# Layer 0 of a graph network: where TensorE takes the first rank products of a pair

### What is the reference?

```python
def reference(x, src, dst, edge_weight, ...):       # x: 6250 x 128, 100000 edges sorted by dst
    h = jnp.maximum(_layernorm(x), 0.0)
    # two convolutions: h = relu(segment_sum((h @ W)[row] * norm[:, None], col) + b)
    x = x + _L0_gnn_ref(h, edge_index, edge_weight, L0_gnn_W1, L0_gnn_b1, L0_gnn_W2, L0_gnn_b2)
    h = jnp.maximum(_layernorm(x), 0.0)
    # w = sigmoid(relu([h[src], h[tgt]] @ W1 + b1) @ W2 + b2); agg = segment_sum(w * h[src], tgt)
    x = x + _L1_gnn_ref(h, edge_index, L1_gnn_W1, L1_gnn_b1, L1_gnn_W2, L1_gnn_b2, gamma, beta)
    return x
```

### What was edited?

TensorE's list of stages for layer 0 and 1 is put in another order, and `ranks_of((0, 1), False)` goes from lag 0 to lag 1, so it is called in part 1 of a pair with the same pair's number. It stands behind `got` and ahead of the other stages of that part. What it computes, the semaphores it waits for and VectorE's order are as they were.

```diff
                     binned = [(8, turned), (2, ranks_of((2,), True)), (4, sorts(0)), (6, sorts(1))] * (layer == 0)
-                    sweep(pe, PARTS * PAIRS, [(lag, got)] + binned + [(0, tiles), (lag + 1, scattered)]
-                          + [(0, ranks_of((0, 1), False))] * (layer == 0), PARTS)
+                    sweep(pe, PARTS * PAIRS, [(lag, got)] + [(1, ranks_of((0, 1), False))] * (layer == 0) + binned
+                          + [(0, tiles), (lag + 1, scattered)], PARTS)
```

### What does the profiler show before the change?

One profiled execution on the slowest core, in us unless ns is written; L12 is line 12 of the kernel. 1 busy time (PEld: TensorE's weight loads), 2 busy tenths in 40 slices (PEclk: granted clock), 3 DMA queues, 4 the chain that ended last, 5 costly groups with the idle time before them and its releaser, 6 DMA issues.

```text
span 2372.3 us, 62360 instructions
## 1 busy us (share of the span) xinstructions
PE 1968.3 (83%) x16750; PEld 1714.0 (72%) x16750; DVE 1608.7 (68%) x4840; ACT 987.2 (42%) x3370; POOL 1484.8 (63%) x1420
## 2 busy tenths in 40 slices
PE   3445899999899978999899887589998899889895
PEld 2223788788788868888788776477777778777775
DVE  5996776776777665565555557567676677667676
ACT  0302444445454443333333326344444444444444
POOL 0407767677677407777777740767677777777770
PEclk9685999999999989999999988799999999999998
DMA  3011322222232233333333323656666666666651
GB/s 93 0 51 48 84 76 76 80 76 76 74 81 76 65 88 93 99 92 95 93 89 97 90 57 117 168 161 167 163 167 173 167 169 165 161 165 167 172 153 58
DMA packets 233601, 257.57 MB, mean 109 GB/s; under 512 B 65120, under 2 KB 200552, under 8 KB 233448
## 3 DMA queue, kind: packets, MB, share of 16 engines
q0 software_dynamic: 53312, 128.54, 20.6%
q1 hardware_dynamic: 180136, 127.44, 19.8%
HBM read 235.29 MB, written 19.84 MB: 108 GB/s over the span
## 4 chain that ended last, share of the span: by engine, by line
PE 39%; issue 16%; POOL 15%; DMA 13%; DVE 10%; DVEq 4%; SPq 1%; ACT 1%; POOLq 0%; ACTq 0%
POOL msg L767 14%; DMA msg<-rows,picked 12%; PE bank L961 6%; PE bank L972 6%; PE bank L1063 4%; PE bank L1036 4%; PE bank L1041 3%; PE bank L952 3%; PE bank L1007 3%; PE bank L1026 3%; PE bank L1066 2%; PE bank L1080 2%; DVEq L1690 2%; DVE raw L1775 2%; PE bank L991 1%
## 5 line engine op out<-in xcount | busy, mean ns | idle before, releaser
L767 POOL DMA_INDIRECT msg<-rows,picked x1372 | 1436.3, 1047 | 604.9 <-issue 375.4
L1198 ACT ACTIVATE kept<-bank,weightS 128x128 f32<-128x128 f32 x1372 | 382.1, 373 | 646.5 <-PE bank L961 595.8
L961 PE MATMUL bank<-tables 128*128 128x128 f32 x2744 | 382.3, 292 | 17.2 <-issue 9.3
L961 PEld LDWEIGHTS bank<-tables 128*128 128x128 f32 x2744 | 342.9, 201 | 52.1 <-issue 18.4
L972 PE MATMUL bank<-tables,kept 64*128 64x128 f32 x5488 | 366.7, 281 | 14.1 <-DVE S L1753 12.7
L972 PEld LDWEIGHTS bank<-tables,kept 64*128 64x128 f32 x5488 | 324.3, 188 | 42.8 <-ACT kept L1198 18.9
L952 PE MATMUL bank<-hot,msg 128*128 128x128 f32 x1568 | 257.8, 294 | 86.5 <-DMA msg<-rows,picked 44.6
L952 PEld LDWEIGHTS bank<-hot,msg 128*128 128x128 f32 x1568 | 212.5, 198 | 126.2 <-issue 87.5
L1739 DVE TENSOR_TENSOR tables<-iota,localS 128x768 f32<-128x768 f32 x224 | 217.5, 971 | 57.3 <-PE bank L972 56.9
L1036 PE MATMUL bank<-msg,ident 128*128 128x512 f32 (+1 forms) x336 | 164.5, 572 | 99.2 <-DMA msg<-rows,picked 98.9
L1733 DVE TENSOR_SCALAR tables<-lines,partIndex 128x768 f32<-128x768 bf16 x224 | 143.6, 641 | 148.0 <-DMA lines<-lists 122.4
(11 more groups left out here) (276 smaller groups left out, 2821.3 us busy)
## 6 DMA issues: line engine op xcount, KB each, us to landing
lines<-lists SPq DMA_DIRECT2D x245, 192.0 KB
msg<-rows,picked POOLq DMA_INDIRECT x1372
bwin<-brows SPq DMA_DIRECT2D x224, 64.0 KB
rows<-tables SPq DMA_DIRECT2D x28, 448.0 KB, 3.1
kept<-places SPq DMA_DIRECT2D x84, 128.0 KB
wT<-lists SPq DMA_DIRECT2D x49, 192.0 KB
kept<-places SPq DMA_DIRECT2D x84, 96.0 KB
lines<-lists SPq DMA_DIRECT2D x35, 224.0 KB
```

Of the source, the lines that this page charges most:

```text
L767: pool.indirect_dma_start(out=msg[:, slot, 0:width], out_offset=None, in_=table[:, :], in_offset=bass.IndirectOffsetOnAxis(ap=picked[:, n, ...
L961: pe.matmul(got_bank(n, k), oneT(c % BUFS)[:, at:at + P], T[:, w, :], start=True, stop=True).then_inc(s_got, 1)
L1198: act.activation(kept[:, w % KEPT, :], got_bank(n, k), ACT.Copy, scale=weightS[:, ds(i * WINDOWS + w, 1)]).then_inc(s_evac, 1)
```

### What were the times without the change?

| what | value |
| --- | --- |
| time, median of 3 runs | 2381.64 us (2371.83 to 2390.2) |
| profiled execution | 2374.11 us, its span 2372.3 us |
| TensorE matmul busy | 1968.3 us (83%) |
| VectorE busy | 1608.7 us (68%) |
| GpSimd busy | 1484.8 us (63%) |
| ScalarE busy | 987.2 us (42%) |
| from 120 to 830 us: TensorE, VectorE, GpSimd busy | 598.38, 521.87, 458.33 of 710 us |

### What happened to the run time?

New time over old: 1.0097, so slower.

| what | before | after |
| --- | --- | --- |
| time, median of 13 runs | 2378.47 us (2371.83 to 2390.2) | 2401.09 us (2391.79 to 2413.17) |
| span of the profiled execution | 2372.3 us | 2399.1 us |
| last scan of layer 0 starts at (L1775) | 778.0 us | 802.78 us |

The change made the kernel slower: the ratio is 1.0097, with a 95% interval of 1.0077 to 1.0117, 22.6 us between the medians. The spans differ by 26.8 us, and the last scan of layer 0 already stands 24.8 us later. The store of layer 0's rows closes the account: the last of its seven issues starts at 879.9 us before and at 907.0 us after, 27.1 us later, so in these two executions nothing is lost or won behind it. The first fence is of before, the second of after; each row tells the count, the shortest, median and longest issue in ns, and the first and last start.

A forecast was written before the change was run, and what follows sets the result against it. The prediction took TensorE to set layer 0, with VectorE close behind; 0.5 us of later start plus 0.7 us of low clock made 1.2 us a pair, times 13 to 14 pairs about 16 us, so 2397 us, range 2384 to 2411.

The forecast's parts named there:

- The step that failed: Layer 0: VectorE waits about 2 us longer for the products, but its 0.80 us wait next part lets only TensorE's delay through.
- TensorE's later start: Layer 0, each pair: picks need VectorE's one-hot, so TensorE starts at 417.3 instead of 416.78, 0.5 us more idle.
- The low clock: Layer 0, after the idle stretch: picks placed first fall wholly under 1.2 GHz, losing 0 to 1.2 us a pair, 0.7 taken.
- The other side: Layer 0: dense picks shorten the slow clock stretch, giving back 1.4 us a pair against 0.5 lost, for about 2370 us.

### Why was the prediction right, and where its step was wrong?

The main cause of the loss is VectorE's wait. In the new order the first rank products lie behind the part's picks, VectorE's next instruction needs them, and it stands idle 4.2 us a pair where it stood idle 0.4. Some 1.7 us of the 3.8 went into waits that it had anyway; the other 2.1 us delayed every later step of the pair, which over the 12 pairs is 25 us. On TensorE this shows as a second wait, 2.0 us a pair for VectorE's fold where it was 1.0. The run that shows it: with only VectorE's rank step moved behind two builds of the next part, TensorE's new order kept, the kernel took 2378.18 us, against 2378.47 before and 2401.09 after. The same move in the kernel before took 2379.74 us, so the move brings nothing of its own. The granted clock is part of the way in which the wait costs time, and no run separates the two wholly: that move took 13.6 us of TensorE's waiting and also 12.0 us of its matmul time away.

- **Direction and size.** The prediction said slower, 2397 us, 2384 to 2411, and within 1% the likeliest. The time was 2401.09 us, 0.97% slower. So 16 us were forecast and 22.6 measured, inside the range. By the trace its two terms, a later start and slower matmuls, are there at about the sizes forecast; a third, 1.0 us a pair in which TensorE waits for the fold, was left out. It counted 13 to 14 pairs, and picks stand ahead of the products in 12.
- **The step that failed.** The prediction took VectorE's longer wait as covered by the 0.80 us that it waited for TensorE in the next part, and let TensorE's own delay alone pass through. The longer wait, 3.8 us a pair on the mean and not about 2, is more than all of VectorE's slack, 1.7 us. What is left delays the fold, and TensorE waits 1.0 us a pair more for that. The prediction put 2 us of extra wait beside 0.8 us of slack and didn't subtract: the step already did not close on its own numbers.
- **TensorE's later start, 0.5 us a pair.** It is there, and it is paid: 3.2 us of idle time for 2.6, 7.8 us over the 12 pairs. With VectorE's step moved on it stayed (36.4 us over 12 pairs), and over 11 pairs TensorE was 5.0 us longer without a matmul than in the kernel before. The kernel was as fast as before all the same, because the same matmuls took 5.1 us less at a granted clock of 0.97 for 0.95.
- **The low clock, 0.7 us a pair.** The mechanism is there as forecast: the 14 pick matmuls took 3.29 us on the mean over 12 pairs, for 2.90 before, and all of TensorE's matmuls 0.6 us a pair more. The one pair that the forecast was read from had 2.50 us, one of the short ones. The slow picks also stretch VectorE's wait, 3.98 us in one pair against 3.28 in one with 18 filler matmuls ahead of the picks, which then ran at full clock and started 0.84 us later. The Trainium skill, "TensorE: Matmul & The Clock Gate", Part 1, says that the throttled state is the default and activity releases it; the trace agrees, for with TensorE kept busy by those fillers the picks ran at 1.00, in 1.73 us. That low clock isn't the main cause: with the fillers in both orders, and so these picks at full clock and an equal start in both, the new one was 30.2 us slower (2398.25 against 2368.04), not less. But that pair of runs doesn't clear the clock either. In the new order it fell in 9 of 12 pairs behind the longer wait for the fold, and over 11 pairs that made 11.8 us of slower matmuls beside 11.4 us of waiting. In the pairs where it stayed up, the new order cost 1.1 us a pair. How the loss divides between order and clock in the changed kernel itself stays open: no run had full clock throughout it.
- **The other side.** That picks ahead might shorten the slow clock stretch, for 2370 us, didn't happen: the clock was at its lower level from the picks' start at 423.7 us until 426.6, through all of them, and over 12 pairs the picks were slower, not faster.

The order decides here because TensorE's matmuls run in the order of the program, and the products had been ready since the scan's end. The Trainium skill says in the same page, Part 2, that only weight loads are pulled ahead and "The MATMULs themselves stay in program order"; the trace agrees, for with the scan done at 423.01 us the first product started at 426.81, behind 14 pick matmuls.

### What carries over to other kernels?

When an instruction moves on an in-order engine, price the delay of the engine that waits for its result before the delay of its own engine. Take that delay from the start of the consumer in both orders, and subtract the consumer's waits in the steps that follow, as sums over all turns and not from one of them. If the consumer can do other work in the gap, its own order can be the cheaper place to mend: here that gave back all of the 22.6 us, and putting the products behind 4 of the picks' 7 windows gave back 21.

When a run is meant to hold the clock equal, compare the busy time of the same work over the whole turn and not only in the stretch that was treated. Here, with the fillers in both orders, the picks were equal, 1.73 against 1.74 us, and 11.8 us of slower matmuls lay elsewhere in the turn.

### What did the runs show that was not expected?

- In this kernel a float32 matmul of 128 by 128 stands in the trace as two: 18 written fillers appear as 36 and took 4.29 us at full clock, and "14 picks" are 7 windows.
- 18 fillers in the idle stretch took the 14 pick matmuls from 3.26 us to 1.73 in the new order, and still that kernel gained only 2.8 us on the changed one (2398.25 against 2401.09). Its picks start 0.84 us later, and behind the wait for the fold its clock fell in 9 of 12 pairs, to a mean of 0.65 over 4.8 us, where the changed kernel's fell in 2.
- With the same fillers and a wait of 1.0 us for the fold, in the old order, the clock fell behind that wait in no pair. The length of the wait alone doesn't decide it: the changed kernel waits 2.0 us there too, and its clock fell in 2 pairs.
- Two groups of matmuls, about 2.1 and 1.7 us long, swapped once a pair at equal start, make 30.2 us of 2368.
